# Attention in a two-layer conditioned transformer: value product turned round, row sums and spread reciprocals moved to VectorE

## The edit

The values become the weights (128 x 32 for two heads) and the transposed probabilities are streamed (64 columns), so that the product comes out with features on partitions, in four strips of 32, which is the layout that `attnT` has; the columns of ones go. The row sums come from a VectorE reduction over the probabilities (`row_sums`), their reciprocals are copied 16 wide (`recips`), TensorE transposes that (`spread_recips`, two transposes a pair), ScalarE copies it to SBUF (`read_spread`), and one VectorE multiplication a pair writes `attnT` (`divide`). With SUMS_DVE = (0, 1, 2, 3) all row sums are VectorE's. ScalarE's order around the first pair changes a little; the scores of the next pair stay behind the value products as they were. Not shown: waits that count pairs (NT) instead of sequences (BS), the names of semaphores, and the GpSimd row sums, which this setting does not use.

```diff
-VW = 2 * HD + 2
-OT0 = 384
+VW = 2 * HD
+SUMS_DVE = (0, 1, 2, 3)
...
-        recip = sb("recip", [P, 2, PP, 2])
-        attn_n = sb("attn_n", [P, 2, PP, 2, HD])
+        sums = sb("sums", [P, 2, 2 * KT, 2, 2])
+        recip = sb("recip", [P, H])
+        wide = sb("wide", [P, H, HD])
+        spread = sb("spread", [P, KT, P])
...
+        attn_num, recipT = bank_o[1][:, 0:D], bank_o[0][:, D:2 * D]
...
+        def sums_taken(n, g):
+
+            if g in SUMS_DVE:
+                return sums_dve, 2 * (len(SUMS_DVE) * n + sum(i <= g for i in SUMS_DVE))
+            return sums_pool, 2 * ((NT - len(SUMS_DVE)) * n + sum(i not in SUMS_DVE for i in range(g + 1)))
...
-            def pv(n, s):
-                if n == 0 and s == 0:
+            def spread_recips(n, t):
+
+                wait(pe, wide_ready, NT * n + t + 1)
+                wait(pe, spread_ready, NT * n + t)
+                if t > 0:
+                    wait(pe, *proj_read(n, t))
+                elif n > 0:
+                    wait(pe, *proj_read(n - 1, NT))
+                    wait(pe, gelu_done, MC * (n - 1) + 3)
+                else:
                     pe.wait_ge(gates_ready, 2)
-                wait(pe, probsT_ready, BS * n + s // 2 * 2 + 2)
-                wait(pe, attnT_ready, BS * n + s - 1)
-                if s < 2 and n > 0:
-                    wait(pe, gelu_done, MC * (n - 1) + 3 + s)
-                if s % 2 == 0:
-
-                    if s >= 2:
-                        wait(pe, *proj_read(n, s // 2))
-                    elif n > 0:
-                        wait(pe, *proj_read(n - 1, NT))
-                for pp in range(PP):
+                for s in range(2):
+                    mm = pe.transpose(recipT[:, s * P:(s + 1) * P], wide[:, s * H // 2:(s + 1) * H // 2, :].rearrange("p h d -> p (h d)"), ident[:, :])
+                mm.then_inc(spread_done, 1)
+
+            def pv(n, t):
+
+                wait(pe, probsT_ready, BS * n + 2 * t + 2)
+                wait(pe, attnT_ready, NT * n + t)
+                if t == 0 and n > 0:
+                    wait(pe, gelu_done, MC * (n - 1) + 4)
+                for s in range(2):
                     for a in range(2):
-                        mm = pe.matmul(bank_o[s % 2][a * S:(a + 1) * S, pp * VW:(pp + 1) * VW], probsT[:, pp % 2, (s % 2 * KT + pp // 2) * P + a * S:(s % 2 * KT + pp // 2) * P + (a + 1) * S], vals[:, s, pp, a, :], start=True, stop=True)
+                        for pp in range(PP):
+                            to, at = a * P + s * S, (s * KT + pp // 2) * P + a * S
+                            mm = pe.matmul(attn_num[pp * VW:(pp + 1) * VW, to:to + S], vals[:, 2 * t + s, pp, a, :], probsT[:, pp % 2, at:at + S], start=True, stop=True)
                 mm.then_inc(pv_done, 1)
...
-            def attn_transpose(n, s):
-                wait(pe, attn_n_ready, BS * n + s + 1)
-                pe.transpose(bank_o[s % 2][:, OT0:OT0 + P], attn_n[:, s % 2, :, :, :].rearrange("p a e d -> p (a e d)"), ident[:, :]).then_inc(attn_nT_done, 1)
...
-                both(pv, 0)
+                pv(n, 0)
+                spread_recips(n, 0)
                 scores(n, l, b, 2)
-                both(attn_transpose, 0)
                 if st.mlp:
                     up(m, lm, 6)
                     up(m, lm, 7)
@@ -593,21 +611,19 @@
                 both(probs_transposes, 1)
                 if st.mlp:
                     down(m, lm, 1, 0, 4)
-                both(pv, 1)
+                pv(n, 1)
+                spread_recips(n, 1)
                 scores(n, l, b, 3)
-                both(attn_transpose, 1)
                 if st.mlp:
                     down(m, lm, 1, 4, MC)
                 project(n, l, 1)
                 both(probs_transposes, 2)
                 if st.mlp:
                     down(m, lm, 2, 0, 4)
-                both(pv, 2)
-                if st.mlp:
-                    down(m, lm, 2, 4, 6)
-                both(attn_transpose, 2)
-                if st.mlp:
-                    down(m, lm, 2, 6, MC)
+                pv(n, 2)
+                spread_recips(n, 2)
+                if st.mlp:
+                    down(m, lm, 2, 4, MC)
                 project(n, l, 2)
                 for s in (6, 7):
                     probs_transposes(n, s)
@@ -615,14 +631,10 @@
                     transposes_a(st.nxt[0], after_step=n)
                 if st.mlp:
                     down(m, lm, 3, 0, 4)
-                for s in (6, 7):
-                    pv(n, s)
-                if st.mlp:
-                    down(m, lm, 3, 4, 6)
-                for s in (6, 7):
-                    attn_transpose(n, s)
-                if st.mlp:
-                    down(m, lm, 3, 6, MC)
+                pv(n, 3)
+                spread_recips(n, 3)
+                if st.mlp:
+                    down(m, lm, 3, 4, MC)
                 project(n, l, 3)
...
+                if x % 4 < 2 or n > 0 or x > 3:
+                    wait(dve, *(sums_taken(n, x // 2 - 2) if x > 3 else sums_taken(n - 1, x // 2 + 2)))
                 dve.tensor_tensor(at, src, row_max[:, x % 2, :].unsqueeze(2).to_broadcast([P, H // 2, S]), ALU.subtract).then_inc(shifted, 1)
 
-            def divide(n, s):
-
-                bank = bank_o[s % 2][:, 0:PP * VW].rearrange("p (a w) -> p a w", a=PP)
-                wait(dve, pv_done, BS * n + s + 1)
-                dve.reciprocal(recip[:, s % 2, :, :], bank[:, :, 2 * HD:2 * HD + 2]).then_inc(recip_done, 1)
-                wait(dve, recip_done, BS * n + s + 1)
-                wait(dve, attn_nT_done, BS * n + s - 1)
-                src = bank[:, :, 0:2 * HD].rearrange("p a (e d) -> p a e d", e=2)
-                dve.tensor_tensor(attn_n[:, s % 2, :, :, :], src, recip[:, s % 2, :, :].unsqueeze(3).to_broadcast([P, PP, 2, HD]), ALU.mult).then_inc(attn_n_ready, 1)
+            def row_sums(n, g):
+                for x in (2 * g, 2 * g + 1):
+                    wait(dve, probs_ready, BS * n + x + 1)
+                    dve.tensor_reduce(sums[:, g % 2, :, x % 2, :], probs[:, x % 4, :].rearrange("p (x e k) -> p x e k", e=2, k=S), AX.X, ALU.add).then_inc(sums_dve, 1)
+
+            def recips(n, g):
+                wait(dve, *sums_taken(n, g))
+                wait(dve, wide_ready, NT * n + g)
+                dve.reciprocal(recip[:, :], sums[:, g % 2, :, :, :].rearrange("p x u e -> p (x u e)")).then_inc(recip_ready, 1)
+                wait(dve, recip_ready, NT * n + g + 1)
+                wait(dve, spread_done, NT * n + g)
+                dve.tensor_copy(wide[:, :, :], recip[:, :].unsqueeze(2).to_broadcast([P, H, HD])).then_inc(wide_ready, 1)
+
+            def divide(n, t):
+                wait(dve, spread_ready, NT * n + t + 1)
+                wait(dve, pv_done, NT * n + t + 1)
+                num = attn_num.rearrange("p (a q) -> p a q", a=KT)
+                dve.tensor_tensor(attnT[:, :, t * P:(t + 1) * P], num, spread[:, :, :], ALU.mult).then_inc(attnT_ready, 1)
...
+                if 0 in SUMS_DVE:
+                    row_sums(n, 0)
                 shift(n, 2)
                 shift(n, 3)
+                recips(n, 0)
                 for g in range(1, BS // 2 + 1):
                     if g == BS // 2 and st.nxt:
                         modulate_a(*st.nxt, m)
-                    divide(n, 2 * g - 2)
-                    divide(n, 2 * g - 1)
+                    divide(n, g - 1)
                     if g < BS // 2 - 1:
                         shift(n, 2 * g + 2)
                     if g < BS // 2 - 1:
                         shift(n, 2 * g + 3)
+                    if g == 2 and 2 not in SUMS_DVE:
+                        recips(n, 2)
                     if st.mlp and g > 1:
                         add_down(m, lm, bm, g - 2)
                     meanwhile(g)
+                    if g == 3:
+                        if 3 in SUMS_DVE:
+                            row_sums(n, 3)
+                        recips(n, 3)
                     add_projection(n, l, b, g - 1)
                     tile_stats_m(n, g - 1)
+                    if g < 3 and g in SUMS_DVE:
+                        row_sums(n, g)
+                    if g == 1 or g == 2 and 2 in SUMS_DVE:
+                        recips(n, g)
                     afterwards(g)
...
-            def read_attnT(n, s):
-                wait(act, attn_nT_done, BS * n + s + 1)
-                if s == 0:
-                    wait(act, proj_done, NT * n)
-                act.activation(attnT[:, :, s * S:(s + 1) * S], bank_o[s % 2][:, OT0:OT0 + P].rearrange("p (k q) -> p k q", k=KT), ACT.Copy).then_inc(attnT_ready, 1)
+            def read_spread(n, t):
+                wait(act, spread_done, NT * n + t + 1)
+                wait(act, attnT_ready, NT * n + t)
+                act.activation(spread[:, :, :].rearrange("p a (s q) -> p s a q", s=2), recipT.rearrange("p (s a q) -> p s a q", s=2, a=2), ACT.Copy).then_inc(spread_ready, 1)
...
-                    for c in (4, 5):
```

(68 more changed lines are left out.)

## The computation

```python
q, k, v = split_heads(modulated(layernorm(x)) @ Wqkv)      # 16 heads of 16
scores = einsum('bhqd,bhkd->bhqk', q, k) * hd ** (-0.5)     # 64 x 64 for each head
attn = softmax(where(mask, scores, -inf), axis=-1)
out = einsum('bhqk,bhkd->bhqd', attn, v)                    # 64 x 16 for each head
x = x + gate_a * (merge_heads(out) @ Wproj + bproj)         # layer 1 has no gates
h = gelu(modulated(layernorm(x)) @ W1 + b1)                 # 1024 wide
x = x + gate_m * (h @ W2 + b2)
```

## The kernel as it stood

| what | value |
|---|---|
| median of 3 runs | 870.82 us (869.14 to 873.81) |
| the profiled execution, its time / its span | 869.75 us / 867.8 us |
| TensorE products busy | 845.8 us, 97% |
| VectorE busy | 614.3 us, 71% |
| ScalarE busy | 509.6 us, 59% |
| GpSimd busy | 375.5 us, 43% |
| chain of waits, share by engine | PE 86%, DVE 7%, issue 3%, ACT 2%, POOL 1% |
| value products (L443) | 2048 instructions, 72.3 us |
| reciprocal of `divide` (L757) | 128, 26.2 us, mean 205 ns |

### One profiled run, no edit

The page is one execution under the profiler, slowest core; times in us unless marked ns, Lnnn a source line. Parts: engine busy times, 40 slices in busy tenths (PEclk is TensorE's granted clock), DMA queues, the critical chain, the costliest instruction groups (busy, mean ns, idle before and its releaser), DMA issues.

```text
span 867.8 us, 19919 instructions
## 1 busy us (share of the span) xinstructions
PE 845.8 (97%) x7572; PEld 743.1 (86%) x7572; DVE 614.3 (71%) x1606; ACT 509.6 (59%) x980; POOL 375.5 (43%) x404
## 2 busy tenths in 40 slices
PE   7989999999999999999998999999999999999998
PEld 6768988888898888988888788898988989898987
DVE  6867786868778587776868858587676768767550
ACT  4547457483754748466483674837567483755733
POOL 4614618174371816439064370713416161341624
PEclk9999999999999999999999999999999999999999
DMA  9401040300303021030400301001010100100000
GB/s 314 111 25 26 2 134 2 96 3 2 98 2 98 2 56 44 2 98 2 125 1 2 101 2 52 2 23 31 2 52 2 53 2 16 39 2 25 2 26 24
DMA packets 32974, 36.86 MB, mean 42 GB/s; under 512 B 2224, under 2 KB 30640, under 8 KB 32880
## 3 DMA queue, kind: packets, MB, share of 16 engines
q1 hardware_dynamic: 32880, 35.60, 14.1%
HBM read 27.08 MB, written 8.52 MB: 41 GB/s over the span
## 4 chain that ended last, share of the span: by engine, by line
PE 86%; DVE 7%; issue 3%; ACT 2%; POOL 1%; DMA 0%; POOLq 0%; DVEq 0%; SPq 0%; ACTq 0%
PE bank_l L499 17%; PE bank_l L355 9%; PE bank_t L355 8%; PE bank_o L355 7%; PE bank_o L443 7%; PE bank_s L412 6%; PE bank_o L454 6%; PE bank_t L425 6%; PE bank_s L355 5%; PE bank_l L479 4%; PE bank_s L407 2%; PE bank_o L448 2%; PE bank_s L341 2%; PE bank_l L484 2%; PE bank_l L341 2%
## 5 line engine op out<-in xcount | busy, mean ns | idle before, releaser
L1141 POOL TENSOR_TENSOR hid_lo<-hid_full,hid_hi 128x512 fp32r<-128x512 f32 x128 | 163.1, 1300 | 74.6 <-ACT hid_hi L985 73.6
L499 PE MATMUL bank_l<-w_hi,hid_hi 128*128 128x256 f32 x480 | 148.4, 309 | 0.0
L499 PE MATMUL bank_l<-w_hi,hid_lo 128*128 128x256 f32 x480 | 134.5, 280 | 0.0
L499 PE MATMUL bank_l<-w_lo,hid_hi 128*128 128x256 f32 x480 | 134.4, 280 | 0.0
L748 DVE TENSOR_REDUCE row_max<-bank_s 128x8 f32<-128x512 f32 x128 | 87.8, 686 | 42.1 <-PE bank_s L412 41.7
L957 ACT ACTIVATE probsT<-bank_t 128x512 f32<-128x512 f32 x128 | 69.7, 599 | 69.8 <-PE bank_t L425 69.8
L952 ACT ACTIVATE probs<-probs 128x512 f32<-128x512 f32 x128 | 75.8, 632 | 46.1 <-DVE probs L751 46.0
L757 DVE RECIPROCAL recip<-bank_o 128x8 f32<-128x8 f32 x128 | 26.2, 205 | 104.1 <-PE bank_o L443 103.8
L1104 POOL TENSOR_TENSOR rstd_m<-ve_m,half_neg 128x3 f32<-128x3 f32 (+1 forms) x32 | 23.3, 728 | 176.2 <-DVE ve_m L651 176.2
L499 PEld LDWEIGHTS bank_l<-w_hi,hid_hi 128*128 128x128 f32 x480 | 92.1, 192 | 1.7
L751 DVE TENSOR_TENSOR probs<-bank_s,row_max 128x512 f32<-128x512 f32 x128 | 88.5, 692 | 4.4
(11 more groups left out here) (153 smaller groups left out, 1999.8 us busy)
## 6 DMA issues: line engine op xcount, KB each, us to landing
x_in<-in_x SPq DMA_DIRECT2D x8, 512.0 KB, 6.6
gate_a<-gate_table SPq DMA_DIRECT2D x16, 256.0 KB, 4.3
gate_m<-gate_table SPq DMA_DIRECT2D x16, 256.0 KB, 5.2
between_layers<-x_attn SPq DMA_DIRECT2D x8, 512.0 KB, 5.8
x_in<-between_layers SPq DMA_DIRECT2D x8, 512.0 KB, 4.9
out<-x_attn SPq DMA_DIRECT2D x7, 512.0 KB, 3.2
stage<-in_w SPq DMA_DIRECT2D x2, 1024.0 KB, 10.5
early<-in_wada SPq DMA_DIRECT2D x1, 1024.0 KB, 8.1
```

Of the source, the lines that this page charges most:

```text
L499: mm = pe.matmul(bank[:, 0:D], hid[x][:, c, t * P:(t + 1) * P], w2[w][:, c, :], start=(c == x == w == 0), stop=(c == MC - 1 and x == 1))
L1141: pool.tensor_tensor(hid[1][:, c, :], hid_full[:, c % 4, :], hid[0][:, c, :].bitcast(F32), ALU.subtract).then_inc(hid_lo_done, 1)
```

## Forecast, written ahead of the run

The prediction took TensorE to bound the kernel, with VectorE costing time only where TensorE would wait. A TensorE gain of 18 us against 19 us of new waits summed to about zero: 872 us, between 850 and 898.

## Measured

Run time went up by 1.1%.

The changed kernel takes 881.7 us (880.77 to 883.05) against 872.18 us before (median of four runs, one more than in the table ahead), a ratio of 1.0114 with a 95% interval of 1.008 to 1.0149: 1.1% slower. The profiled execution took 883.05 us with a span of 881.3 us.

What follows compares the result with a forecast made beforehand.

Steps and rivals of the forecast that it cites:

- a gain of 18 us on TensorE: Value products and transposes on TensorE: 0.16 + 0.12 = 0.28 us saved a pair, times 64.
- 19 us of new waits: TensorE waiting for VectorE's added work: 0.9 us a step in layer 1, 1.5 in layer 0; 8 x 2.4.
- The products overlap: Value products on TensorE: column strips overlap as the scores' row halves do, so a pair falls from 1.06 to about 0.9 us.
- The two transposes: TensorE's two transposes a pair stay, now back to back: from 0.37 to near 0.25 us a pair.
- The place of VectorE's waits: VectorE's added 1.1 us a pair falls into idle time in the first two pairs, but not after the last scores.
- Their size: TensorE's waits for VectorE: 0.9 us a step in layer 1 and 1.5 in layer 0, 19 us in all.
- The first step: Step 0, attention alone: not priced separately; the sum put waits at 1.5 us a step throughout layer 0.
- The fast rival: Value products overlap fully, 0.6 us a pair, and VectorE's tail stays hidden: 848 us; faster by over 0.5% had chance 0.35.

## Afterwards

### Why the range held and the sum did not

The main cause of the outcome is VectorE's row sums, above all those of the last two pairs of each step: they stand between the last scores and the last projection, and TensorE waits for them. With all row sums left out the changed kernel took 849.5 us instead of 881.7, which is 0.9756 of the kernel before. With only those of the last two pairs left out it took 852.6 us.

The prediction expected 872 us between 850 and 898, about no change, as the sum of a gain of 18 us on TensorE and 19 us of new waits. 881.7 us lies in the range. Its mechanism was right, both terms were too small, and the first step was priced like all others. That the sum came within 10 us is partly luck: the gain was 30 us and not 18, the waits grew by 29 and not 19, and 13 us of longer instructions, which it did not have, came on top.

**The products overlap: right, and mis-sized.** The prediction took the products of a pair from 1.06 to about 0.9 us, on the model of the scores, which run in two halves of the rows. They took 0.58, so the products gave 30.4 us (72.3 to 41.9 over the run) where 10 were forecast. The row of the changed kernel (start us, us, what):

```profile
719.65 0.65 PE bank_o L465 x32
```

is the first pair of a step, right behind a wait; later pairs show 0.58. With the same products ordered so that one strip of 32 output partitions is finished before the next begins, a pair took 1.32 us. The Trainium skill ("TensorE: Matmul & The Clock Gate", Part 3: Packing small matmuls) says that small products whose outputs lie in different strips of 32 PSUM partitions run concurrently, with 2.38 times the speed for three strips at 512 columns. These runs agree in kind: four strips at 64 columns, 1.32 us strip after strip against 0.58 in turn, 2.3 times.

**The two transposes: a small miss.** The two transposes that TensorE makes for each pair (of the spread reciprocals, where it turned the result back before) were to fall from 0.37 to 0.25 us when back to back. They stayed at 0.37, so 8 of the 18 us of gain did not exist.

**The place of VectorE's waits: right.** The prediction said that the work falls into idle time in the first two pairs and not behind the last scores. Leaving out the sums of pairs 2 and 3 alone gave steady steps of 49.8 and 49.3 us, exactly those of the kernel without any sums.

**Their size: too small.** The prediction put TensorE's waits at 1.5 us a step in layer 0 and 0.9 in layer 1. They are 2.6 and 1.3: TensorE's waits in step 5, of layer 0, of the changed kernel (us in total, times, longest us):

```profile
PE bank_o L452 <- DVE wide L778: 1.4, 1, 1.4
PE bank_o L472 <- DVE attnT L784: 1.2, 1, 1.2
```

and in step 12, of layer 1:

```profile
PE bank_o L472 <- DVE attnT L784: 0.7, 1, 0.7
PE bank_o L452 <- DVE wide L778: 0.4, 1, 0.4
PE bank_o L465 <- ACT hid_full L1007: 0.2, 1, 0.2
```

The kernel before shows no such wait in either of these steps. VectorE's busy time rose by 90.6 us, 1.42 us a pair, where 1.1 was forecast: the two reductions took 1.27 us (forecast 1.2), but the reciprocal and the copy 0.25 and 0.53 on average where 0.5 stood for both. The prediction also set this work against 1.45 us in which VectorE idled behind the last scores. That wait stands in step 7, the last of layer 0, which the change in fact shortened (54.5 to 54.1 us). In step 5 of the kernel before, VectorE idled only once behind the last scores:

```profile
312.07 1.29 DVE L668 TENSOR_TENSOR tmp_mod<-bank_s,mod_mul 128x512 f32<-128x512 f32 x2 [0.36 <-PE bank_s L341]
```

and in step 12, of layer 1, for 1.57 us:

```profile
673.13 0.21 DVE L757 RECIPROCAL recip<-bank_o 128x8 f32<-128x8 f32 x1 [0.55 <-PE bank_o L443]
...
676.29 0.42 DVE L774 TENSOR_TENSOR x_attn<-bank_o,x_in 128x256 f32<-128x256 f32 x1 [0.53 <-PE bank_o L454]
...
678.00 1.29 DVE L668 TENSOR_TENSOR tmp_mod<-bank_s,mod_mul 128x512 f32<-128x512 f32 x2 [0.49 <-PE bank_s L341]
```

VectorE's timeline in the changed kernel, behind the last scores of step 5, shows the added work in line:

```profile
318.47 1.26 DVE L770 TENSOR_REDUCE sums<-probs 128x8 f32<-128x512 f32 x2
319.77 0.25 DVE L775 RECIPROCAL recip<-sums 128x16 f32<-128x16 f32 x1
320.06 0.29 DVE L778 COPY wide<-recip 128x256 f32<-128x256 f32 x1
...
323.78 1.28 DVE L770 TENSOR_REDUCE sums<-probs 128x8 f32<-128x512 f32 x2
325.09 0.26 DVE L775 RECIPROCAL recip<-sums 128x16 f32<-128x16 f32 x1
325.38 0.29 DVE L778 COPY wide<-recip 128x256 f32<-128x256 f32 x1
...
326.85 1.27 DVE L680 TENSOR_TENSOR tmp_mod<-bank_s,mod_mul 128x512 f32<-128x512 f32 x2
328.03 1.28 DVE L686 TENSOR_TENSOR tmp_mod<-tmp_mod,mod_add 128x512 f32<-128x512 f32 x2
329.23 0.41 DVE L784 TENSOR_TENSOR attnT<-bank_o,spread 128x256 f32<-128x256 f32 x1
```

Two times 1.8 us of sums, reciprocal and copy, 3.6 us, stand between the last scores and the modulation, and the last division stands behind it. An estimate from these timelines: 3.6 us and two divisions at 0.34 are added, two times 0.88 us of the old reciprocals and divisions go, so 2.5 us net; less the idle time before, 2.2 us are left in layer 0 and 0.9 in layer 1, against measured waits of 2.6 and 1.3. The Trainium skill ("VectorE: DVE Perf Modes", the perf-mode tier table) lists tensor_reduce as an operation that exists only at the base rate; the trace agrees, with 678 ns on average for 512 elements a partition although the input lies in SBUF, about as slow as the row maximum from PSUM at 686.

**The first step: missed.** The sum charged step 0 with 1.5 us of waits, like every step of layer 0. Step 0 has attention alone, so scores, sums, spread, division and projection follow one another with nothing beneath: it went from 44.8 to 51.7 us, half of the 13.5 us between the profiled spans. Without row sums it took 46.6. TensorE stood idle for 11.0 us of it instead of 6.6, and was busy for 40.7 instead of 38.2. The second part, at least, is tied to the clock: between 38 and 62 us the granted clock was 0.80 where the kernel before had 0.93, and sixteen score instructions at 49.8 us took 1.76 us (0.89 before), as long as at the lower of TensorE's two clock levels (1.2 and 2.4 GHz); between 38 and 44 us TensorE had been busy for only 3.4 of 6 us, and for 4.8 in the kernel before. How much of the 6.9 us is the clock and how much the longer chain was not separated.

**What cancels in a steady step.** In layer 1 the products give 4 x 0.48 = 1.9 us and the waits take 1.3. TensorE's busy time in step 12 fell only from 50.8 to 49.5 us, so its other instructions took 0.6 us longer, among them those that start behind a wait (the last projection 1.13 us instead of 0.86). About nothing is left, and the step went from 50.8 to 50.7 us. In layer 0 VectorE also has the gates, the waits are 2.6 us, and the step grew by 1.1. Over the run, the waits at the two transposes and the projection rose from 5.3 to 34.0 us, and the instructions other than the value products took 13 us longer (products 30.4 us less, TensorE's busy time 17.3 less). That is how 30 us less work in the products became 1.1% more time.

**The fast rival: half true, and its sum is off.** The prediction also named full overlap, 0.6 us a pair, with VectorE's tail hidden, at 848 us. The overlap came true and the hidden tail did not. By the prediction's own terms that case adds up to 872 - 19 (64 x 0.3) - 19 = 834 us; where 848 came from it does not say. That the kernel without row sums took 849.5 us does not bear it out: there 30 us of products became only 20 us of time.

### What to carry to other kernels

When one engine is 97% busy and another 71%, work moved from the first to the second is not free: ask where in the step the second has its idle time. Here, outside the first step, half of the moved reductions cost nothing, and the other half about as much as the products had won (29 against 30 us). Read the idle time in a step that repeats: the last step of layer 0 had 1.45 us of it and the steps before it 0.36. A step without the other work that hides a chain, such as the first one, must be counted by itself. Before moving an instruction that waits back in one engine's order, look at which engines wait in order for its result: moving the two small transposes of every pair later cost 30 us, nearly all of it, it seems, from the two pairs where they went behind the scores, although TensorE itself had something useful to do in their place.

### What the runs showed of the hardware

- Sixteen float32 products with 128 x 32 weights and 64 streamed columns took 0.58 us when neighbours went to the four strips of output partitions in turn, and 1.32 us strip after strip: 18 against 41 ns an instruction. The rate of a projection (0.84 ns a column) would have given 54 ns without overlap, so strip after strip was faster than that estimate too. Why is open.
- Value products with 64-column weights and 34 streamed columns took 33 ns an instruction in the kernel before. Fewer streamed columns did not make them cheaper than 64 columns with narrow weights in rotation.
